# A quantised two-layer feed-forward kernel: chunk exchange by way of device memory, the last tile in halves, and new instruction orders

**Profiler page.** How to read it: one execution, slowest core, us unless ns; L and a number is a source line. 1 busy time by engine, 2 the same in 40 slices (tenths; PEclk the granted TensorE clock), 3 DMA queues, 4 the chain that set the end, 5 groups by cost and what they waited for, 6 DMA issues and landing times.

```text
span 156.0 us, 3051 instructions
## 1 busy us (share of the span) xinstructions
PE 114.8 (74%) x862; PEld 88.0 (56%) x862; DVE 140.0 (90%) x301; ACT 129.5 (83%) x191; POOL 113.0 (72%) x148
## 2 busy tenths in 40 slices
PE   1010112569899999999989999998899899797173
PEld 1010112424897659895867887585778787553151
DVE  1699999999999999999999999999999789899912
ACT  4799999988989999998999799988975298777620
POOL 0144799999999999999999999991680154575330
PEclk9999999999999999999999999999999999999759
DMA  4999999600000000000000010010000010010001
GB/s 91 396 383 383 384 394 368 210 0 0 2 6 0 0 0 0 6 0 0 4 0 0 2 38 0 2 36 4 0 0 0 4 34 0 34 42 0 34 0 67
DMA packets 7120, 11.40 MB, mean 73 GB/s; under 512 B 576, under 2 KB 5440, under 8 KB 7104
## 3 DMA queue, kind: packets, MB, share of 16 engines
q1 hardware_dynamic: 7024, 11.21, 20.3%
q10 hardware_dynamic: 80, 0.00, 0.0%
HBM read 10.16 MB, written 1.05 MB: 72 GB/s over the span
## 4 chain that ended last, share of the span: by engine, by line
DVE 29%; PE 29%; issue 20%; ACT 9%; POOL 7%; DMA 2%; DVEq 1%; SPq 0%; ACTq 0%; POOLq 0%
PE bank L971 15%; PE had_pair L976 8%; DVE nd L1346 5%; PE bank L966 5%; DVE nd L1354 4%; DVE h_both L1528 2%; DMA k_pl<-fT_dram 2%; POOL hw_both L448 2%; DVE sF L1475 2%; ACT hw_both L755 2%; ACT qF L703 1%; DVE h L1448 1%; DVE rate_ps L1386 1%; DVE xk_pl L1329 1%; ACT sg L678 1%
## 5 line engine op out<-in xcount | busy, mean ns | idle before, releaser
L1354 DVE TENSOR_TENSOR_SCAN nd<-rate_ps,nd 128x256 f32<-128x256 f32 x32 | 20.9, 672 | 0.2
L448 POOL TENSOR_TENSOR hw_both<-h_both,lnw_sb 128x512 f32<-128x512 f32 x12 | 15.3, 1275 | 5.9 <-DVE h_both L1528 5.6
L962 PE MATMUL bank<-wsum,ones 128*128 128x1 f32 x12 | 3.1, 325 | 20.7 <-ACT wg L642 7.2
L976 PE MATMUL had_pair<-const_sb,hC 128*128 128x128 f32 x128 | 17.4, 279 | 0.7 <-DVE hB L1462 0.5
L976 PE MATMUL had_pair<-const_sb,hT 128*128 128x128 f32 x128 | 17.4, 279 | 0.0
L976 PEld LDWEIGHTS had_pair<-const_sb,hC 128*128 128x128 f32 x128 | 15.7, 192 | 1.6 <-issue 1.5
L976 PEld LDWEIGHTS had_pair<-const_sb,hT 128*128 128x128 f32 x128 | 15.8, 191 | 1.4 <-issue 0.5
L962 PEld LDWEIGHTS bank<-wsum,ones 128*128 128x128 f32 x12 | 2.9, 291 | 21.2 <-issue 21.1
L315 POOL TENSOR_TENSOR ekv_pl<-ek_pl,k_pl 128x512 f32<-128x512 f32 x4 | 5.7, 1415 | 9.7 <-DVE ek_pl L1325 9.7
L1386 DVE RECIPROCAL rate_ps<-dprod 128x256 f32<-128x256 f32 x7 | 12.2, 1745 | 0.0
L1528 DVE SCALAR_TENSOR_TENSOR h_both<-bank,s,sg 128x512 f32<-128x512 f32 x16 | 11.9, 743 | 0.3 <-PE bank L971 0.2
(11 more groups left out here) (135 smaller groups left out, 399.7 us busy)
## 6 DMA issues: line engine op xcount, KB each, us to landing
stage<-w0g_dram SPq DMA_DIRECT2D x1, 1024.0 KB, 5.5
stage<-w0u_dram SPq DMA_DIRECT2D x1, 1024.0 KB, 9.2
stage<-w0d_dram SPq DMA_DIRECT2D x1, 1024.0 KB, 12.6
hw_both<-w1g_dram SPq DMA_DIRECT2D x1, 1024.0 KB, 14.3
h_both<-w1u_dram SPq DMA_DIRECT2D x1, 1024.0 KB, 11.6
x_pl<-x_dram SPq DMA_DIRECT2D x1, 1024.0 KB, 13.9
stage<-w1d_dram SPq DMA_DIRECT2D x1, 1024.0 KB, 12.0
out_dram<-x_pl SPq DMA_DIRECT2D x8, 128.0 KB, 1.7
```

Source lines behind the costliest of these rows:

```text
L448: TT(hw[t % 2][:, cols(j)], h1[t % 2][:, cols(j)], lnw_sb[:, cols(j)], ALU.mult).then_inc(hw_set[j], 1)
L976: last = MM(dst[:, g * P:(g + 1) * P], src[:, HB * j + g, :], matrix, start=True, stop=True)
L1354: nc.vector.tensor_tensor_scan(rows, decay[:, l, kk, b:b + 1].to_broadcast([P, T]), rows, 0.0, ALU.mult, ALU.add).then_inc(back_set[m], 1)
```

**Old kernel.**

- time, median of 3 runs: 157.34 us (157.15 to 158.53)
- the profiled execution's own time: 157.79 us
- its span: 156.0 us
- VectorE busy: 140.0 us (90%), 301 instructions
- ScalarE busy: 129.5 us (83%), 191 instructions
- TensorE busy: 114.8 us (74%), 862 matmuls
- GpSimd busy: 113.0 us (72%), 148 instructions
- chain that ended last, by engine: DVE 29%, PE 29%, issue 20%, ACT 9%, POOL 7%, DMA 2%

**Task.**

```python
# conditioning, per layer: decay, u and time factor tf are small
num = nf + nb - ekv + euk * v          # nf, nb: forward and backward scans of ekv = exp(k) * v
den = df + db - ek + euk               # df, db: the same of ek = exp(k)
cond = sigmoid(x) * num / max(den, 1e-8) * (0.8 + 0.2 * tf)

# feed-forward, layer 0: H is a Walsh-Hadamard transform along the channels
h = silu(bit(H(c), w_gate)) * bit(H(c), w_up)      # [tokens, 1024]
x = x + bit(H(h), w_down)                          # H over 1024 = 8 chunks x 128
# feed-forward, layer 1
h = silu(bit(c, w_gate)) * bit(c, w_up)
x = x + bit(rms_norm(h) * ln_weight, w_down)
# bit(a, w): per-token absmax rounding of a to 8 bits, ternary w, product, scales back
```

**Change tried.** In tiles 1 to 6 of layer 0 the chunk transform is one product of 512 columns for each half in place of four of 128, with `had8` as the stationary operand, which leaves the result untransposed. The halves are stored to a buffer in device memory, and eight DMA transfers load them back to hC with chunks and partitions exchanged; the back transposes (t2) and the copies to hC are gone there. Tile 7's rounding, transposing and down projection go in halves, in both layers. Part of the per-token scales are computed on GpSimd in place of VectorE. UNITS takes layer 0's third sequence before layer 1's first, and the orders of all engines and of the banks are new.

```diff
-UNITS = ((0, 0), (0, 1), (1, 0), (0, 2), (1, 1), (0, 3), (1, 2), (1, 3))
-MIXED_BY_POOL = (5,)
+UNITS = ((0, 0), (0, 1), (0, 2), (1, 0), (0, 3), (1, 1), (1, 2), (1, 3))
+MIXED_BY_POOL = (2,)
+SWAPPED = (1, 2, 3, 4, 5, 6)
+HALVED = (7,)
+SCALED_BY_POOL = {"in0": (3, 7), "F": (0, 4, 5, 6, 7), "in1": (0, 1, 2, 3, 5, 6, 7), "H": (0, 1, 3, 5), "facH": (1, 6)}
...
-    "b8.0.0 b8.1.0 F.0.0 F.1.0 b8.2.0 b8.3.0 F.2.0 F.3.0 b8.4.0 b8.5.0 F.4.0 F.5.0 b8.6.0 b8.7.0 F.6.0 F.7.0",
+    "b8.0.0 b8.1.0 F.0.0 b8.2.0 F.1.0 b8.3.0 F.2.0 b8.4.0 F.3.0 b8.5.0 F.4.0 b8.6.0 F.5.0 b8.7.0 F.6.0 F.7.0",
...
+        swap = nc.dram_tensor("swap", (max(1, len(SWAPPED)), P, IK, P), F32).ap()
...
+            def store_chunks(t, j):
+                n = SWAPPED.index(t)
+                sp.wait_ge(hB_set[j], t + 1)
+                sp.dma_start(swap[n][:, HB * j:HB * (j + 1), :], half(hB[t % 2], j)).then_inc(swap_out[n % 2], 16)
+
+            def load_swapped(t):
+                n = SWAPPED.index(t)
+                sp.wait_ge(swap_out[n % 2], 32 * (n // 2 + 1))
+                if t >= 1:
+                    sp.wait_ge(f_ready[0], t)
+                    sp.wait_ge(f_ready[1], t)
+                for g in range(IK):
+                    sp.dma_start(hC[JG * g:JG * (g + 1)], swap[n].rearrange("(c i) g t -> g i c t", c=IK)[g]).then_inc(swap_in, 16)
...
             def hadamard_chunks(t, j):
                 pe.wait_ge(hT_set[j], t + 1)
-                hadamard(claim_had("b8", t, j), j, hT, had8, b_ready[j])
+                dst = claim_had("b8", t, j)
+                if t in SWAPPED:
+                    MM(dst, had8, half(hT, j).rearrange("p g t -> p (g t)"), start=True, stop=True).then_inc(b_ready[j], 1)
+                else:
+                    hadamard(dst, j, hT, had8, b_ready[j])
...
             def hadamard_within(t, j):
-                pe.wait_ge(hC_set[j], t + 1)
+                if t in SWAPPED:
+                    pe.wait_ge(swap_in, 16 * IK * (SWAPPED.index(t) + 1))
+                else:
+                    pe.wait_ge(hC_set[j], plain(t) + 1)
                 hadamard(claim_had("F", t, j), j, hC, had128, f_ready[j])
...
+            def transpose_normed_half(t, j):
+                pe.wait_ge(qH_half[j], 1)
+                claim("t4", t, j)
+                transposes(ps16_of("t4", t, j), lambda g: low16(hw[t % 2], HB * j + g), HB, t4_half[j], ident16[:])
+
+            def down_half(dst, j, q, w, ready):
+                for g in range(HB * j, HB * (j + 1)):
+                    last = MM(dst, q[:, g, :], w[:, g, :], start=g == 0, stop=g == IK - 1)
+                if j:
+                    last.then_inc(ready, 1)
...
+            def token_scale(what, sc, t, floor, max_set, scaled):
+                pool.wait_ge(max_set, t + 1)
+                if handed(what, t):
+                    pool.wait_ge(scaled, t)
+                TS(sc[:, 1:2], sc[:, 0:1], floor, 1.0 / 127, ALU.max, ALU.mult).then_inc(scaled, 1)
...
```

In TensorE's new order the work between a tile's two transform steps reads, for tile 1:

```diff
             hadamard_chunks(1, 1)
             transpose_back(0, 1)
-            hadamard_in(2)
             hadamard_within(0, 0)
-            hadamard_in(3)
+            transpose_in0(2)
             hadamard_within(0, 1)
-            transpose_back(1, 0)
-            transpose_in0(2)
-            transpose_back(1, 1)
+            gate0(2, 0)
             up0(2, 0)
-            gate0(2, 0)
+            gate0(2, 1)
             up0(2, 1)
-            gate0(2, 1)
+            transpose_h(2, 0)
+            transpose_h(2, 1)
+            transpose_rotated(0)
+            hadamard_chunks(2, 0)
+            hadamard_in(4)
+            down0(0)
+            hadamard_chunks(2, 1)
+            transpose_in0(3)
             hadamard_within(1, 0)
```

More of the change, by code:

```diff
@@ L88, in unit, with plain, handed, scaled_x @@
     return UNITS.index((l, b))
+def plain(t):
+    return sum(n not in SWAPPED for n in range(t))
+def handed(what, t):
+    return t >= 1 and (t in SCALED_BY_POOL[what]) != (t - 1 in SCALED_BY_POOL[what])
+def scaled_x(b):
+    return sum(n not in X_BY_VECTOR for n in range(b))
 def part_of(b):
@@ L168, in adaln_ffn_kernel @@
         sF = [sb(f"sF{i}", [P, 8]) for i in range(2)]
-        sH = [sb(f"sH{i}", [P, 8]) for i in range(2)]
+        sH = [sb(f"sH{i}", [P, 12]) for i in range(2)]
         had_pair = ctx.enter_context(nc.psum_tensor("had_pair", [P, 2 * HALF], F32))
@@ L214, in adaln_ffn_kernel @@
              "y1_ready", "out_set"))
+        swap_out, swap_in = sems("swap_out"), sem("swap_in")
+        maxF_half, qF_half, t3_half, qFT_half, sq_half, maxH_half, qH_half, t4_half, qHT_half = (sems(n) for n in
+            ("maxF_half", "qF_half", "t3_half", "qFT_half", "sq_half", "maxH_half", "qH_half", "t4_half", "qHT_half"))
+        ms_half = sem("ms_half")
         def drained(what, t, j):
@@ L298, in _ @@
             load_weight(5)
-            for t in range(NT):
-                sp.wait_ge(out_set, t + 1)
-                sp.dma_start(out.rearrange("(t p) c -> p t c", p=P)[:, t:t + 1, :], x_pl[:, t:t + 1, :]).then_inc(out_done, 16)
+            store_chunks(1, 0)
+            store_chunks(1, 1)
+            load_swapped(1)
+            store_chunks(2, 0)
+            store_chunks(2, 1)
+            load_swapped(2)
+            store_chunks(3, 0)
+            store_chunks(3, 1)
+            load_swapped(3)
+            store_chunks(4, 0)
+            store_chunks(4, 1)
+            load_swapped(4)
+            store_chunks(5, 0)
+            store_chunks(5, 1)
+            load_swapped(5)
+            store_chunks(6, 0)
+            store_chunks(6, 1)
+            load_swapped(6)
+            write_out(0)
+            write_out(1)
+            write_out(2)
+            write_out(3)
+            write_out(4)
+            write_out(5)
+            write_out(6)
+            write_out(7)
             sp.wait_ge(out_done, 16 * NT)
@@ L480, in _ @@
-            dequant_in0(0)
             scale_x(1)
             floor_den(0, 1)
+            dequant_in0(0)
+            den_product(0, 1)
+            cross(0, 1)
+            with_x(1)
             dequant_in0(1)
-            cross(0, 1)
-            den_product(0, 1)
+            times_v(3)
+            own_v(0, 2)
+            butterfly(1)
+            weight_round(2)
+            add_den(0, 2)
+            floor_den(0, 2)
+            den_product(0, 2)
+            add_num(0, 2)
+            scale_x(2)
@@ L486, in _ @@
+            cross(0, 2)
+            dequant_in0(2)
+            with_x(2)
+            scale_rotated(0)
+            mix0(2)
+            butterfly(2)
+            scale_in0(3)
+            own_v(1, 0)
+            dequant_rotated(0)
             add_den(1, 0)
-            times_v(3)
-            with_x(1)
+            own_v(0, 3)
+            dequant_in0(3)
+            add_num(1, 0)
+            add_den(0, 3)
             floor_den(1, 0)
-            add_num(1, 0)
-            butterfly(1)
+            dequant_in0(4)
@@ L508, in _ @@
+            scale_x(3)
+            add_num(0, 3)
+            dequant_rotated(1)
+            cross(0, 3)
+            with_x(3)
+            dequant_in0(5)
+            weight_round(4)
+            butterfly(3)
+            dequant_rotated(2)
+            scale_in1(0)
             own_v(1, 1)
             add_den(1, 1)
-            with_x(2)
+            quantise_in1(0)
             floor_den(1, 1)
-            dequant_rotated(1)
+            dequant_in1(0)
+            add_num(1, 1)
             den_product(1, 1)
-            butterfly(2)
@@ L534, in _ @@
-            cross(0, 3)
-            cut(1, 2, 1)
-            with_x(3)
+            dequant_rotated(3)
+            own_v(1, 2)
+            times_ln(0, 0)
+            cross(1, 1)
+            times_ln(0, 1)
+            dequant_in0(6)
+            weight_round(5)
+            scale_in0(7)
+            own_v(1, 3)
+            dequant_in0(7)
+            scale_in1(1)
+            scale_rotated(4)
+            quantise_in1(1)
+            cut(1, 2, 1)
+            inverse_rms(0)
+            add_den(1, 2)
@@ L537, in _ @@
+            scale_normed(0)
+            floor_den(1, 2)
+            den_product(1, 2)
+            scale_in1(2)
+            add_num(1, 2)
+            dequant_in1(1)
+            dequant_rotated(4)
+            cross(1, 2)
+            dequant_in1(2)
             quantise_normed(0)
+            scale_rotated(5)
             dequant_normed(0)
[L539 to L542, removed]
             times_ln(1, 0)
-            butterfly(3)
@@ L562, in _ @@
-            dequant_rotated(4)
+            scale_normed(1)
+            times_ln(2, 0)
+            add_den(1, 3)
+            factor_normed(1)
+            dequant_rotated(5)
+            scale_in1(3)
+            floor_den(1, 3)
+            den_product(1, 3)
+            add_num(1, 3)
+            scale_rotated(6)
+            times_ln(2, 1)
+            dequant_in1(3)
+            inverse_rms(2)
+            cross(1, 3)
+            dequant_normed(1)
+            times_ln(3, 0)
```

(387 more changed lines are left out.)

837 lines of the change are left out of this document (346 added, 491 removed), and 23 rows, old and new, of the table BANKS.

**Predicted.** VectorE, with the largest sum (140.05 us of a 156.00 us span), was taken to set the pace. From 157.3 us, 5 us for its relief and 1.5 us for the end gave about 151 us, range 146 to 157.

**Effect.** Faster: a run takes 6.0% less time than it did.

The kernel after takes 148.52 us (median of 4 runs, 148.31 to 148.92), against 157.94 us for the kernel before beside it (157.15 to 158.65): a ratio of 0.9396, 95% interval 0.9363 to 0.943, or 9.4 us less.

A forecast was written before the change was run, and what follows sets the result against it.

The forecast's parts named there:

- eleven copies for ScalarE and one for VectorE: Six of eight tiles lose their back transposes and two copies each; ScalarE gains 6.6 us, VectorE 0.7 us.
- the rival: Trip takes 9 us rather than 6, TensorE stands still 2 us in each of six tiles, about 160 us; slower: chance 0.17.
- VectorE sets the pace: Whole kernel: VectorE has the largest sum, 140.05 us of a 156.00 us span, and so bounds the time.
- The estimate of VectorE's relief: VectorE's list: copies, roundings and some twenty scales lost, about four passes added, net 5 us off 140.
- some 5 us less work for TensorE: Tiles losing back transposes: eight pass in about 0.9 us, so over six tiles TensorE gains some 5 us.
- The round trip: Exchange through device memory: 2.5 us for two stores and 3 us for eight loads, so 5 to 6 us.
- The other work that hides it: New TensorE order: about 7 us of other work between the two transforms, so the trip should mostly hide.
- The end: Last tile's chain, which runs alone: work in halves should take 1 to 2 us off.

**Why the prediction was right, and where its reasons were not.**

The prediction was 151 us with a range of 146 to 157; the kernel took 148.5 us. Direction and range were right, the gain was 9.4 us rather than 6.5. That the number came so near is in part luck: a sum of VectorE's own work and a shorter end stood in for a gain that came in large part from TensorE and ScalarE.

**Main cause.** The exchange by way of device memory takes, in each of six tiles, eight transposes off TensorE and two copies of 128x512 off ScalarE (in one of the six off VectorE). (The prediction counted eleven copies for ScalarE and one for VectorE; the program has ten and two. Its sum stays the same, since it counted all three copies to hC that VectorE lost.) With the transposes put back on TensorE and all twelve copies on ScalarE as spare work, and all else as in the kernel after, the kernel took 154.0 us: 5.4 of the 9.4 us, at the places where the spare work stood and with two copies more on ScalarE than it had before. With TensorE's part alone put back it took 151.1 us, so about 2.6 us belong to TensorE and the rest, by subtraction, to ScalarE, each within about 1 us. Putting the per-token scales back on VectorE cost 1.9 us, and making the last tile whole again 1.7 us. With all three undone it took 157.9 us, the time of the kernel before. The gain needs the new orders, which let the exchange run beside other work (see the rival below).

**The step that failed: "VectorE sets the pace", and so a middle term of its own work alone.** The estimate of VectorE's relief was 5 us, and the profile shows 140.05 to 134.12, so 5.9 us. But the price was put on one engine alone: the prediction counted some 5 us less work for TensorE and 6.6 us for ScalarE, and took neither into its sum. With TensorE's and ScalarE's work put back VectorE had almost the same work (135.08 us), and still the kernel lost 5.4 us: between 40 and 120 us VectorE was busy 73.7 of 80 us and not 78.2, since it waited for a transformed tile or a silu. With all three parts undone VectorE had 3 us less work than in the kernel before and ScalarE 1.8 us more, and the time did not move. Here engines that are all nearly full, work in order and feed one another made one limit together; the sum left out what the relieved TensorE and ScalarE give back through VectorE's waits. The Trainium skill, page "Perfetto Trace Analysis", section "Identifying the Most-Contended Engine", takes the engine with the highest occupancy to be the most contended one, to be optimised first; in this case VectorE had it (90% of the span), and about half of the gain or more came from the others. VectorE's work does count: 3.1 us of scales put back on it cost 1.9 us.

**The round trip.** It was put at 5 to 6 us and took about 8 in tile 2: the eight load issues on SyncE follow one another at a median of 431 ns, which makes 3.6 us, and the forecast was built from landings alone. The other work that hides it was put at 7 us; the time from the end of the first transform to the start of the second was 9.4 to 12.4 us over the six tiles (in tile 1 from 41.1 to 52.3 us), and the copy to hB, some 1.7 us in tile 2, has to fit into it too. That the trip still hid is luck: both were put too short, and the two errors cancelled. TensorE's products waited 0.2 us for the exchange in the whole kernel, its weight loads 0.9 us.

**The rival, that TensorE stands still for the trip,** described the old order well. With the exchange put alone into the kernel before, in its old orders, the kernel took 174.7 us against 158.5, and TensorE waited 15.6 us for the loads, while its mean granted clock fell from 0.978 to 0.937. So the new orders bring no measurable time of their own (with the three parts undone the ratio to the kernel before was 0.9977), yet in the old orders, which were not made for it, the exchange costs 16 us. That they were made for the exchange is also the limit of this finding: how good another order without the exchange could be was not tried. The Trainium skill, page "DMA: Bandwidth & Descriptors", section "Rules for kernel authors", advises to issue a DMA early, compute, and wait on its semaphore late; these two runs show what that is worth here, 0.2 against 15.6 us of waiting.

**The end.** Halving the last tile was put at 1 to 2 us, and undoing the halves alone cost 1.7 us. The number was right, its reason only in part. The stretch from the last gated product to the last sum was 6.01 us in the kernel after, 8.42 us with the halves undone and 8.98 us in the kernel before. In the kernel after it ran at a granted TensorE clock of 1.00 (2.4 GHz); with the halves undone the clock fell to 0.50 (1.2 GHz) within it, at about 139 us, and the eight last products took 1.89 us in place of 1.05, eight transposes 1.04 in place of 0.62. By these rows an estimated 1.26 of the 2.41 us are the clock's and 1.15 us the halves'. The prediction had no term for the clock. All four runs with the halves undone had a lower mean clock (0.969 to 0.978) than the four of the kernel after (0.987 to 0.998), so undoing them brought the lower clock along; why it did is open.

**What to carry to other kernels.**

Where several engines are nearly full in the same stretch, price a change on each of them: put the removed work back as spare work on one engine at a time, and the run tells what its relief was worth at that place. A long round trip can cost almost nothing if the in-order engine that needs it has enough other work between the two ends, as here, so count that work in the order before the trip is put in, and count the issues of the DMA queue as part of the trip. When a change brings a mechanism and a new order together, test the mechanism in the old order and the old work in the new one; here neither gained anything measurable alone. Before a shorter end is credited to a change, compare the granted clock of the two ends.

**What the runs showed of the hardware that was not expected.**

SyncE's issues for the exchange in the kernel after (ns min/median/max of one issue, first and last start us):

```profile
L329 SPq DMA_DIRECT2D hC<-swap x48: 303/431/1353, 44.1 to 101.0; - x48
L320 SPq DMA_DIRECT2D swap<-hB x12: 337/338/343, 40.6 to 94.6; - x12
```

An issue of a 64 KB load to 16 partitions took SyncE 431 ns (median of 48, 303 to 1353), one of a 256 KB store 338 ns: in these rows SyncE's time goes by the number of issues, not by the bytes, and eight of them took longer than the 2.4 us that one load needs to land. The Trainium skill, page "DMA: Bandwidth & Descriptors", section "Issuing engines are not separate DMA queues", calls the sequencer's time to initiate a DMA usually small relative to the DMA itself; in this trace it is 3.6 of a trip of 8 us. Whether issuing half of the loads from a second engine would shorten the trip was not tried.

One product of 512 columns in 32-bit floats took TensorE about as long as four of 128. Each such product leaves two records in this trace (the 12 wide products of six tiles are counted as 24), a transpose one. From TensorE's timeline of the kernel after (start us, us, line, operation, count):

```profile
38.93 1.02 PE L1180 MATMUL had_pair<-hT,const_sb 128*128 128x512 f32 x2
39.79 0.60 PE L1131 MATMUL bank<-const_sb,hB 128*128 128x128 f32 x4
...
41.53 1.06 PE L1141 MATMUL had_pair<-const_sb,hC 128*128 128x128 f32 x8
42.42 0.28 PE L1131 MATMUL bank<-ident,q 128*128 128x128 f16 x2
```

One wide product (two records) holds the engine from 38.93 us to the next instruction at 39.79, 0.86 us; four narrow ones (eight records) from 41.53 to 42.42, 0.89 us. The wide form of the first transform thus saved weight loads (88.0 us before, 73.4 us after, with the transposes' share) but hardly any time of TensorE by itself.
